# Which engine rounds the weights: ten roundings move from VectorE to ScalarE in a cross-attention kernel on eight cores

## The chip, the cores and the metric

The kernel runs on the 8 cores of one Trainium2 chip, one batch element per core, with no exchange between cores. The time is that of the slowest core in device microseconds. The engines of a core are TensorE (PE; its weight loads are PEld), VectorE (DVE), ScalarE (ACT), GpSimd (POOL) and SyncE (SP), which here issues all DMAs.

## The reference

For each of 8 elements, with 128 rows of x (512 wide) and 128 rows of context:

```
xn     = rmsnorm(layernorm(x)) * ln_weight
q      = xn @ w_q.T ; k = ctx @ w_k.T ; v = ctx @ w_v.T        # 32 heads of 128
score  = q k^T + position_bias, masked ; p = softmax(score)    # per head, 128 x 128
mid    = x + layernorm(x) + (p v) @ w_out.T
z      = layernorm(mid)
out    = mid + top-1 routed LoRA of z (8 experts, rank 16)
```

The four weight matrices are 4096 x 512 in float32, 33.5 MB together, and every core reads all of them.

## The kernel before

**Tiling.** The 32 heads are worked through in 8 groups of 4. Of each of the four weight matrices (letters k, q, v, o) a group needs four blocks of 128 x 512. Blocks are loaded in units: single blocks (128 x 512) in the first group and for the output weights of the last group but one, pairs (128 x 1024, 512 KB) everywhere else. `UNITS` lists the 72 units in the order in which TensorE uses them; `("v", g, 2, 2)` is the second half of the values' weights of group g. Units 0 to 11 are k, q, v of the first group; unit 5 is the second block of q, unit 9 the second of v, and unit 13 the second half of k of group 1.

**Rounding.** TensorE multiplies in fp32r, a rounded float32. To keep the precision, each operand is split into `high`, the rounded value, and `low`, the rest, and each product is made of three matmuls: high x high, high x low, low x high. So each unit is (1) loaded to one of 14 `raw` slots, (2) rounded to one of 8 `high` slots by a copy (`round_unit`: line 340 on ScalarE, 462 on VectorE), (3) given its `low = raw - high` by a subtraction (`low_unit`: line 468 on VectorE, and for units 2 and 6 of the first group line 290 on GpSimd), (4) used by TensorE. A raw slot is loaded anew when its `low` is made (the load of unit m waits for that of unit m - 14), a high slot is written anew when TensorE has used it (m - 8). The sets of line 84 say which engine makes the rounding; whatever isn't in a set is ScalarE's.

**Order.** All engines walk through one list, `STEPS`, and each has its own instructions queued in that order. For the middle groups it is:

```
k1 norm(g-1) k2 q1 q2 turn_p(g-1) turn_k(g) v1 heads(g-1) turn_q(g) v2 o1 scores(g) o2
```

A letter with 1 or 2 is the projection by the first or second half of that weight (o: the output product of group g-1). `scores` are the q k^T matmuls; behind them VectorE runs `shift_scores` (line 479: adds the masked bias, takes the row's maximum) and ScalarE four exponentials (`exps`, line 368). `norm` is VectorE's `norm_probs` (lines 485 to 489). `turn_p`, `turn_k`, `turn_q` are transposes on TensorE of the probabilities and of k and q, each followed by a copy on ScalarE (`probs_t` line 376; `k_t`, `q_t` line 363). `heads` is p v; ScalarE rounds it (`heads_high`, line 383), VectorE makes the rest (`low_heads`, line 494), and o needs both. ScalarE copies the projections out (`k_rows`, `q_rows` line 349; `values` line 356). `turn_q` waits for the copy `k_t`, since both transposes use one bank.

**How far ahead.** At the step of unit n an engine rounds, or subtracts, the units up to a distance ahead (line 88): 5 for the roundings and 4 for the subtractions from the middle on, less at the start. The engine's own roundings come just before the subtraction of the same unit on VectorE. In the last two groups the order differs: half of an output product is held back and two roundings stand ahead of `q_rows`.

GpSimd adds the mask to the bias of each group (line 284) when the bias has landed.

Of the kernel before, what the change touches and what calls it, by code (L numbers as in the profile page):

```python
# [80 lines left out]

POOL_HIGHS = set()
FIRST_POOL_HIGHS, FIRST_POOL_LOWS = set(), {2, 6}
DVE_HIGHS, FIRST_DVE_HIGHS = {("v", 2), ("o", 2)}, {5, 9, 13}

# [732 lines left out]
```

## Time and profile before

| what | value |
|---|---|
| median of 3 runs | 144.65 us (144.6 to 144.75) |
| profiled execution | 144.05 us |
| its span on the slowest core (core 0) | 142.2 us |
| spans of cores 0 to 7 | 142.2, 142.2, 140.8, 141.8, 140.8, 142.2, 140.9, 142.0 us |
| mean granted TensorE clock of the cores | 0.96 to 1.00 |
| busy on core 0 | TensorE 90%, VectorE 87%, ScalarE 68%, GpSimd 14% |
| HBM read | 36.73 MB, 260 GB/s over the span |

The times of all rows are in us from the start of the span of that core, unless ns is said. Matmuls are pipelined and their ends are modelled, so a full TensorE row isn't TensorE at its peak; where it stands still shows in the idle time before an instruction and in the distance of two equal places in successive groups. The granted clock on core 0 is 1.00 from 16.4 us to the end.

### The profile page before, as it was taken

Reading aid. Unit: us, or ns where it says so; the run is one execution under the profiler, and the core shown is the slowest. Engines: PE = TensorE matmul, PEld = TensorE weight load, DVE = VectorE, ACT = ScalarE, POOL = GpSimd, SP = SyncE. Lnnn points to the kernel's source line nnn. Section 1 sums busy time; section 2 is a strip of 40 time slices with the busy share of each in tenths; the row PEclk is TensorE's granted clock in tenths of the full one; section 3 lists DMA queues with packets and bytes.
Section 4 is the critical chain, followed back from the end, with each engine's and each line's share of the span. In section 5 each row is a group of like instructions: output and inputs, shape, how many; then the busy total and the mean of one; then the engine's idle time right before and its main releaser. Section 6 shows DMA issues by size and latency. Waiting matters only on the chain.

```text
span 142.2 us, 2146 instructions; the slowest of 8 cores (140.8 to 142.2 us)
## 1 busy us (share of the span) xinstructions
PE 128.5 (90%) x673; PEld 105.4 (74%) x673; DVE 123.2 (87%) x247; ACT 97.2 (68%) x192; POOL 19.2 (14%) x28
## 2 busy tenths in 40 slices
PE   5648999969999999998999999989999599999882
PEld 5525688658788988696888888868878488977870
DVE  0188999999979997999979997999799999799672
ACT  4264689887787878789569939890999069485340
POOL 3012440300030005000300030009400300000000
PEclk9985699999999999999999999999999999999999
DMA  3999999999999999999999999999999970000002
GB/s 83 195 306 305 315 325 301 350 366 329 314 347 340 320 280 335 312 312 354 335 356 328 351 328 346 309 292 311 321 336 329 317 289 23 5 0 0 0 0 74
DMA packets 12682, 37.13 MB, mean 261 GB/s; under 512 B 1664, under 2 KB 1920, under 8 KB 12672
## 3 DMA queue, kind: packets, MB, share of 16 engines
q1 hardware_dynamic: 12672, 37.00, 80.6%
q8 instruction: 5, 0.08, 0.2%
q14 instruction: 5, 0.04, 0.1%
HBM read 36.73 MB, written 0.26 MB: 260 GB/s over the span
## 4 chain that ended last, share of the span: by engine, by line
DVE 35%; PE 22%; DMA 17%; issue 12%; ACT 10%; SPq 1%; DVEq 0%; ACTq 0%
DVE low L468 23%; DMA raw<-in_weights 17%; ACT high L340 4%; ACT probs L368 4%; DVE high L462 4%; PE project_bank L631 3%; PE project_bank L633 3%; PE project_bank L632 3%; DVE heads_low L494 2%; PE out_bank L647 1%; PE score_bank L704 1%; PE heads_bank L727 1%; PE turn_bank L680 1%; DVE small L506 1%; PE out_bank L643 1%
## 5 line engine op out<-in xcount | busy, mean ns | idle before, releaser
L468 DVE TENSOR_TENSOR low<-raw,high 128x1024 fp32r<-128x1024 f32 (+1 forms) x70 | 82.4, 1206 | 7.6 <-ACT high L340 6.8
L340 ACT CAST high<-raw 128x1024 fp32r<-128x1024 f32 (+1 forms) x54 | 50.1, 948 | 8.7 <-DMA raw<-in_weights 8.7
L631 PE MATMUL project_bank<-high,ct_high 128*128 128x512 f32 x64 | 27.7, 433 | 3.4 <-DVE low L468 3.4
L633 PE MATMUL project_bank<-high,ct_low 128*128 128x512 f32 x64 | 25.8, 404 | 0.0
L632 PE MATMUL project_bank<-low,ct_high 128*128 128x512 f32 x64 | 25.7, 402 | 0.0
L368 ACT ACTIVATE probs<-probs,neg_max 128x128 f32<-128x128 f32 x32 | 12.5, 391 | 16.0 <-DVE neg_max L479 16.0
L284 POOL TENSOR_TENSOR probs<-bias_in,mask_add 128x512 f32<-128x512 f32 x8 | 12.0, 1495 | 80.7 <-DMA bias_in<-in_bias 77.3
L631 PEld LDWEIGHTS project_bank<-high,ct_high 128*128 128x128 f32 x64 | 12.4, 194 | 6.4 <-DVE low L468 4.6
L633 PEld LDWEIGHTS project_bank<-high,ct_low 128*128 128x128 f32 x64 | 12.4, 194 | 2.9
L631 PE MATMUL project_bank<-high,xt_high 128*128 128x512 f32 x32 | 13.0, 406 | 1.5 <-DVE low L468 1.4
L632 PEld LDWEIGHTS project_bank<-low,ct_high 128*128 128x128 f32 x64 | 12.5, 196 | 1.8
L633 PE MATMUL project_bank<-high,xt_low 128*128 128x512 f32 x32 | 12.5, 391 | 0.0
L632 PE MATMUL project_bank<-low,xt_high 128*128 128x512 f32 x32 | 12.5, 391 | 0.0
L647 PE MATMUL out_bank<-high,heads_low 128*128 128x512 f32 x28 | 9.5, 408 | 2.6 <-DVE heads_low L494 2.6
L643 PE MATMUL out_bank<-high,heads_high 128*128 128x512 f32 x28 | 11.7, 418 | 0.0
L462 DVE CAST high<-raw 128x1024 fp32r<-128x1024 f32 (+1 forms) x18 | 11.5, 641 | 0.0
L644 PE MATMUL out_bank<-low,heads_high 128*128 128x512 f32 x28 | 11.0, 392 | 0.0
L631 PEld LDWEIGHTS project_bank<-high,xt_high 128*128 128x128 f32 x32 | 6.1, 192 | 3.8 <-DVE low L468 2.6
L647 PEld LDWEIGHTS out_bank<-high,heads_low 128*128 128x128 f32 x28 | 4.9, 188 | 5.3 <-DVE heads_low L494 4.5
L704 PEld LDWEIGHTS score_bank<-k_t,q_t 128*128 128x128 f32 x64 | 8.3, 191 | 0.6
L727 PEld LDWEIGHTS heads_bank<-probs_t,values 128*128 128x128 f32 x64 | 8.3, 191 | 0.6
L704 PE MATMUL score_bank<-k_t,q_t 128*128 128x128 f32 x64 | 8.5, 275 | 0.0
(113 smaller groups left out, 179.6 us busy)
## 6 DMA issues: line engine op xcount, KB each, us to landing
raw<-in_weights SPq DMA_DIRECT2D x56, 512.0 KB, 18.0
raw<-in_weights SPq DMA_DIRECT2D x16, 256.0 KB, 7.7
bias_in<-in_bias SPq DMA_DIRECT2D x8, 256.0 KB, 17.7
router_sb<-in_router SPq DMA_DIRECT2D x1, 272.0 KB, 16.9
ct_in<-in_ctx_t SPq DMA_DIRECT2D x1, 256.0 KB, 3.1
x_in<-in_x SPq DMA_DIRECT2D x1, 256.0 KB, 5.6
lora_sb<-in_lora_b SPq DMA_DIRECT2D x1, 256.0 KB, 19.5
out<-y SPq DMA_DIRECT2D x2, 128.0 KB, 1.8
```

The costliest lines, as they stand in the source:

```text
L284: nc.gpsimd.tensor_tensor(probs[:, g % 2], bias_in[:, g % 2], mask_add[:].unsqueeze(1).to_broadcast([P, GH, S]), ALU.add).then_inc(bias_ma ...
L340: nc.scalar.copy(high[:, m % SPLIT_SLOTS, columns(m)], raw[:, m % RAW_SLOTS, columns(m)]).then_inc(act_high, 1)
L368: nc.scalar.activation(probs[:, g % 2, j, :], probs[:, g % 2, j, :], ACT.Exp, bias=neg_max[:, j:j + 1], scale=-1.0, accum_out=sums[:, j:j ...
L462: nc.vector.tensor_copy(high[:, m % SPLIT_SLOTS, columns(m)], raw[:, m % RAW_SLOTS, columns(m)]).then_inc(dve_high, 1)
L468: nc.vector.tensor_tensor(low[:, n, cols], raw[:, m % RAW_SLOTS, cols], high[:, n, cols].bitcast(F32), ALU.subtract).then_inc(dve_low, 1)
L631: nc.tensor.matmul(project_bank(w, g)[:], rows_high[:, c, :], w_high, start=(c == 0), stop=False)
L632: nc.tensor.matmul(project_bank(w, g)[:], rows_high[:, c, :], w_low, start=False, stop=False)
L633: last = nc.tensor.matmul(project_bank(w, g)[:], rows_low[:, c, :], w_high, start=False, stop=(c == C - 1))
L643: nc.tensor.matmul(out_bank[:], heads_high[:, g % 2, head(j)], w_high, start=(g == 0 and j == 0), stop=False)
L644: nc.tensor.matmul(out_bank[:], heads_high[:, g % 2, head(j)], w_low, start=False, stop=False)
L647: last = nc.tensor.matmul(out_bank[:], heads_low[:, g % 2, head(j)], w_high, start=False, stop=(g == NG - 2 and j == GH - 1))
L704: last = nc.tensor.matmul(score_place(j), q_t[:, head(j)], k_t[:, head(j)], start=True, stop=True)
```

## The change

The second halves of the values' weights (7 units of 1024 columns) and units 5, 9 and 13 are rounded by ScalarE instead of VectorE. Only the second halves of the output weights stay with VectorE. Each engine makes its roundings at the place that its own queue gives them, so on ScalarE they come 5 units ahead of TensorE and before the copies of the same step. Nothing else changes: the same units, slots, subtractions and transfers.

```
-DVE_HIGHS, FIRST_DVE_HIGHS = {("v", 2), ("o", 2)}, {5, 9, 13}
+DVE_HIGHS, FIRST_DVE_HIGHS = {("o", 2)}, set()
```

## Rows read from the trace of the kernel before

**Rows 1.** The page: busy time, DMA share in tenths, GB/s by slice; transfers.

```profile
PE 128.5 (90%) x673; PEld 105.4 (74%) x673; DVE 123.2 (87%) x247; ACT 97.2 (68%) x192; POOL 19.2 (14%) x28
...
DMA  3999999999999999999999999999999970000002
GB/s 83 195 306 305 315 325 301 350 366 329 314 347 340 320 280 335 312 312 354 335 356 328 351 328 346 309 292 311 321 336 329 317 289 23 5 0 0 0 0 74
...
raw<-in_weights SPq DMA_DIRECT2D x56, 512.0 KB, 18.0
```

**Rows 2.** Waits of TensorE, 30 to 131 us: total, times, longest.

```profile
PE out_bank L647 <- DVE heads_low L494: 2.6, 3, 1.6
```

**Rows 3.** Timeline of TensorE: start, duration, what, [idle before, releaser].

```profile
111.99 0.74 PE L647 MATMUL out_bank<-high,heads_low 128*128 128x512 f32 x2 [1.62 <-DVE heads_low L494]
```

**Rows 4.** Timeline of TensorE, the first matmul of `scores` in four groups.

```profile
67.28 0.39 PE L704 MATMUL score_bank<-k_t,q_t 128*128 128x128 f32 x2
...
81.35 0.27 PE L704 MATMUL score_bank<-k_t,q_t 128*128 128x128 f32 x1
...
96.34 0.27 PE L704 MATMUL score_bank<-k_t,q_t 128*128 128x128 f32 x1
...
112.57 0.27 PE L704 MATMUL score_bank<-k_t,q_t 128*128 128x128 f32 x1
```

**Rows 5.** Groups by line and form: count | busy us, mean ns | idle.

```profile
L340 ACT CAST high<-raw 128x1024 fp32r<-128x1024 f32 x41 | 42.7, 1053 | 4.2 <-DMA raw<-in_weights 4.1
...
L462 DVE CAST high<-raw 128x1024 fp32r<-128x1024 f32 x15 | 10.3, 686 | 0.0
```

**Rows 6.** Timeline of VectorE, 83 to 115 us.

```profile
83.93 0.28 DVE L479 CUSTOM_DVE_ANT_0 probs<-score_bank,probs 128x128 f32<-128x128 f32 x1
...
86.87 1.23 DVE L468 TENSOR_TENSOR low<-raw,high 128x1024 fp32r<-128x1024 f32 x1 [0.88 <-ACT high L340]
...
89.03 0.69 DVE L462 CAST high<-raw 128x1024 fp32r<-128x1024 f32 x1
...
99.01 0.28 DVE L479 CUSTOM_DVE_ANT_0 probs<-score_bank,probs 128x128 f32<-128x128 f32 x1
...
111.25 0.69 DVE L494 TENSOR_TENSOR heads_low<-heads_bank,heads_high 128x512 fp32r<-128x512 f32 x1
...
114.70 0.28 DVE L479 CUSTOM_DVE_ANT_0 probs<-score_bank,probs 128x128 f32<-128x128 f32 x1
```

**Rows 7.** Timelines of ScalarE and TensorE, 74 to 78 us.

```profile
74.76 1.05 ACT L340 CAST high<-raw 128x1024 fp32r<-128x1024 f32 x1 [1.26 <-DMA raw<-in_weights]
...
76.19 0.59 ACT L376 COPY probs_t<-probs_bank 128x512 f32<-128x512 f32 x1
...
77.25 0.38 PE L727 MATMUL heads_bank<-probs_t,values 128*128 128x128 f32 x2
```

**Rows 8.** Timelines: core 0 (TensorE), then core 2 (ScalarE, TensorE).

```profile
106.57 0.27 PE L727 MATMUL heads_bank<-probs_t,values 128*128 128x128 f32 x1
...
104.11 1.05 ACT L340 CAST high<-raw 128x1024 fp32r<-128x1024 f32 x1 [0.91 <-DMA raw<-in_weights]
...
106.23 0.35 PE L727 MATMUL heads_bank<-probs_t,values 128*128 128x128 f32 x1 [0.37 <-issue]
```

**Rows 9.** Tile `raw`: the issue at 84.2 us, ns and us to landing.

```profile
L247 SPq DMA_DIRECT2D raw<-in_weights x1: 604/604/604, 84.2 to 84.2; - x1
...
DMA to landing us min/median/max: 19.5/19.5/19.5
```

**Rows 10.** Timelines of ScalarE and TensorE near 121 us.

```profile
120.34 0.61 ACT L363 COPY k_t<-turn_bank 128x512 f32<-128x512 f32 x1
...
121.43 0.60 PE L680 MATMUL turn_bank<-ident,q_rows 128*128 128x128 f32 x4
```

**Rows 11.** Timelines of VectorE and TensorE, 27 to 30 us.

```profile
27.34 2.31 DVE L468 TENSOR_TENSOR low<-raw,high 128x1024 fp32r<-128x1024 f32 x1
...
29.70 0.50 PE L631 MATMUL project_bank<-high,xt_high 128*128 128x512 f32 x1 [1.43 <-DVE low L468]
```

## The prediction

> **What bounds the kernel now.** The page comes first [rows 1]. TensorE is busy for 128.5 us, VectorE for 123.2, ScalarE for 97.2, and the DMA engines are at nine tenths or more in nearly every slice until about 115 us. A weight transfer lands 18.0 us after its issue; at some 325 GB/s, about the middle of the slices, that is 5.9 MB or eleven units of 512 KB in flight. The transfers are a full queue, and asking earlier for a unit doesn't bring it much earlier. So three resources run close together, and busy shares don't say which of them a change relieves.
>
> The waits of TensorE between 30 and 131 us come next [rows 2]: it waited 2.6 us for `low_heads`, in three places. The longest stands in [rows 3], 1.62 us at 111.99. The third view is the beat of TensorE, from one group's `scores` to the next [rows 4]: 14.07 us from 67.28 to 81.35, then 14.99, then 16.23. The first turn held no wait, so 14.07 us is what a group costs TensorE, and 0.92 + 2.16 = 3.08 us of the last two turns are waits with the refill behind each. VectorE's own beat, from `shift_scores` to `shift_scores`, is 99.01 - 83.93 = 15.08 us and then 15.69 [rows 6]. From 81 to 113 us VectorE is the bound; between 67 and 81 us TensorE is; behind 113 us TensorE works through units that landed long before.
>
> **What the change removes and adds.** Ten roundings leave VectorE: seven of the values and unit 13 with 1024 columns, units 5 and 9 with 512. The narrow ones counted as half a wide one each (an estimate, a little low), that is nine wide ones: by [rows 5] 9 x 0.686 = 6.2 us off VectorE and 9 x 1.053 = 9.5 us onto ScalarE, 106.7 us in all, still less than the other two engines. The sum of work grows by 3.3 us; what counts is where it stands.
>
> **On VectorE, per group.** The removed instruction stands at 89.03, right behind `norm_probs`, and takes about 0.7 us of the queue. VectorE has one idle place per group, 0.88 us before 86.87, where it waits for ScalarE's four exponentials and one rounding [rows 6]. The new rounding comes behind that one in ScalarE's order, so this wait stays and nothing is added to it. ScalarE then has the half of the values done one rounding later, at 86.87 + 1.05 = 87.9, ahead of VectorE's 89.03. So the beat goes from 15.08 to about 14.4 us, still a little over TensorE's 14.07.
>
> **Between 30 and 77 us: nearly nothing.** TensorE's few waits here would go, but ScalarE is held by a transfer. At 74.76 it starts a rounding after 1.26 us of waiting for the data, only then come `q_rows` and, at 76.19, `probs_t`, which is done at 76.78; TensorE's `heads` starts at 77.25 [rows 7]. However fast VectorE becomes, that `heads` comes forward by 0.4 us at most. I take -0.4 us here, and nothing as the other bound.
>
> **Between 77 and 113 us: the gain.** Without the waits for VectorE the next limited `heads`, at 106.57 [rows 8], would come forward by 0.4, by the 0.92 us of the turn before, and by 0.26 us more (106.57 - 96.34 is 10.23 us; the same step of the turn without waits took 77.25 - 67.28 = 9.97): 1.6 us. But a second transfer limits there: the unit rounded ahead of that turn's `q_rows` was issued at 84.2 and took 19.5 us, so it landed at 103.7 [rows 9]. How long it takes from that landing to `heads`, when nothing else holds it, is seen on core 2 [rows 8]: the rounding starts at 104.11 after a wait for the data, `heads` at 106.23, 2.1 us later. On core 0 this gives 105.8, -0.8 us instead of -1.6. Then the wait at 111.99, the other 2.16 - 0.26 = 1.9 us of its turn, goes: `low_heads` began 111.25 - 99.01 = 12.24 us behind its `shift_scores`; with a lead of 1.9 us there and 0.7 in this turn it starts at 108.6 and ends at 109.3, when TensorE wants it (111.99 - 1.9 - 0.8 = 109.3). So -2.7 us at `scores`: 109.9 in place of 112.57.
>
> The lead of 1.9 us at 99.01 is a choice: three groups at 0.72 give 2.2, and ScalarE's `heads_high`, behind the landings of [rows 7], takes some of it; the bounds are 0.7 (one group's) and 2.9 us (four).
>
> **The tail: some of it is given back.** From those exponentials on, ScalarE goes without a gap to `k_t`, which ends at 120.95, 6.25 us behind VectorE's 114.70 [rows 6, 10]; with the added rounding 7.2. TensorE's `turn_q`, which waits for that copy, stands at 121.43: the slack is 0.48 us, and the rounding costs 0.95. So the tail lets through VectorE's lead at 114.70 less 0.47 us and no more, whatever TensorE gained before. The lead is 1.9 + 0.7 = 2.6 us, so 2.1 us come through; 0.6 of the 2.7 are given back. Late next is nothing: `heads` and `scores` of the last group follow on TensorE at their own pace.
>
> **The start.** ScalarE rounds unit 13 ahead of `q_t`, a table load and `values`, so `shift_scores` of group 0 and the rounding behind it come 0.3 to 0.8 us later. TensorE however stands still until 29.70, for a subtraction of 2.31 us at 27.34 [rows 11] where others take 1.23; it ran beside an addition of GpSimd. Moved back it overlaps less, and I take 0.2 us at 29.70, which the 1.5 us of waits that go before 77 us swallow. Bounds: a gain of 0.5 and a loss of 0.8 us there, neither of which passes the landing at 74.76.
>
> **Sum.** -2.1 us. The profiled execution took 144.05 us with a span of 142.2, and the median of the three runs, 144.65, is 0.6 above it. So 142.55, put at 142.6 us.
>
> The fully busy slices show 280 to 366 GB/s [rows 1]. The Trainium skill, "HBM Reference", Specifications (TRN2), puts a core's share at about 358 GB/s where both cores of a pair stream. The trace comes up to it in single slices and lies about a tenth below on the whole; by that page a fuller queue could still be served up to a tenth faster, and both landing limits would soften, which is the case (a) below.
>
> **Rivals.**
> (a) Transfers have room. For it: the rate swings between slices. Against: the DMA row shows no free tenth with eleven units in flight. If units land 1 us earlier, both limits go and VectorE's lead at 114.70 grows to its bound of 2.9 + 0.7 = 3.6 us; 3.6 - 0.47 = 3.1 come through: 141.5 us.
> (b) VectorE's lead stays smaller, since one of GpSimd's additions falls whole onto a subtraction where it doesn't now, 1.1 us as at 27.34 [rows 11]. Lead 1.5, gain 1.0: 143.6 us.
> (c) The lead is only one group's, 0.7 us, because VectorE now waits for ScalarE and the landings where its own roundings stood: gain 0.2, 144.4 us, no change that can be told.
> (d) The other sign: ScalarE's one queue. Below a lead of 0.47 us at 114.70 the rounding's 0.95 us comes out on TensorE at `turn_q`. With no lead it is 0.5 us, 145.1; and 145.9 if the first group's 0.8 us comes through as well. For it: ScalarE is held by landings already, and each of its copies now stands behind one more rounding. Against: even with 106.7 us of work ScalarE stands still for a quarter of the span, and most of that is free to absorb one rounding per group.
>
> **Chances.** Forecast 0.50, (a) 0.10, (b) 0.15, (c) 0.10, (d) 0.15. About 0.2%, 0.3 us, is what a measurement of this kernel can tell from no change. So faster 0.75, same 0.10, slower 0.15. The forecast's own range is 142.0 to 143.3. The range of 8 in 10 goes from (a) over (c) to a little short of the mild end of (d): 141.5 to 144.9 us.
>
> **What the profile after would show.** VectorE's beat at about 14.4 us from 84 us on; no wait of TensorE for `low_heads` near 112 us; `heads` near 76.9 and 105.8 right behind a `probs_t` that hangs on a landing; a new wait of half a microsecond before the `turn_q` of the last group; ScalarE waiting some 6 to 10 us less in sum for `shift_scores`; weight landings where they were. It is wrong if landings move with VectorE, if the first group pushes TensorE past 30.5 us for good, or if ScalarE's queue holds `probs_t` in a middle group where no landing does.

## The result, and the profile after

| | median | range |
|---|---|---|
| before, 6 runs | 144.62 us | 142.93 to 145.0 |
| changed kernel, 6 runs | 142.57 us | 141.71 to 142.96 |

The ratio of the changed kernel to the one before is 0.9888, with a 95% interval of 0.9847 to 0.9929: faster by 1.1%. Its profiled execution took 142.49 us, with spans of 138.9 to 140.7 us; the slowest is now core 2. Any kernel has some executions, here and below, in which one die shows a lower granted clock and the time is some per cent longer: the ratios leave them out, the medians count them.

The page of the changed kernel, core 2, the lines that answer to [rows 1], and ScalarE's roundings:

```profile
PE 128.3 (91%) x673; PEld 105.2 (75%) x673; DVE 117.7 (84%) x237; ACT 106.2 (76%) x202; POOL 18.6 (13%) x28
...
GB/s 98 126 337 320 308 326 333 345 333 335 327 327 326 331 292 334 320 346 323 333 337 324 336 337 327 304 315 303 337 327 347 312 340 105 9 0 0 0 0 75
...
L340 ACT CAST high<-raw 128x1024 fp32r<-128x1024 f32 (+1 forms) x64 | 59.7, 951 | 13.7 <-DMA raw<-in_weights 13.5
...
raw<-in_weights SPq DMA_DIRECT2D x56, 512.0 KB, 18.6
```

Compared on one core, VectorE is busy for 6.2 us less and ScalarE for 8.2 more on core 0, and for 4.5 less and 8.5 more on core 2. No slice moves more than 347 GB/s, and a unit takes 18.6 us to land in place of 18.0 on core 2 (18.2 in place of 18.0 on core 0). Unit 60, whose landing near 104 us the prediction took for a limit, was even asked for later on core 0, at 85.2 us in place of 84.2, and landed 18.1 us later in place of 19.5. This answers to [rows 9]:

```profile
L247 SPq DMA_DIRECT2D raw<-in_weights x1: 931/931/931, 85.2 to 85.2; - x1
...
DMA to landing us min/median/max: 18.1/18.1/18.1
```

The waits of TensorE from 30 to 131 us on core 2, which answer to [rows 2] (total, times, longest):

```profile
PE heads_bank L727 <- issue: 1.3, 2, 0.9
PE project_bank L631 <- DVE low L468: 1.0, 1, 1.0
PE probs_bank L714 <- DVE probs L489: 0.5, 1, 0.5
```

The wait for `low_heads` is gone. In its place TensorE stands still before `heads`. What that wait hangs on is seen in the timelines, first core 0 from 74 us on, which answers to [rows 7], then core 2 from 104 us on, which answers to [rows 8]:

```profile
74.62 1.05 ACT L340 CAST high<-raw 128x1024 fp32r<-128x1024 f32 x1 [1.56 <-DMA raw<-in_weights]
...
76.05 0.59 ACT L376 COPY probs_t<-probs_bank 128x512 f32<-128x512 f32 x1
...
76.73 0.35 PE L727 MATMUL heads_bank<-probs_t,values 128*128 128x128 f32 x1 [0.75 <-issue]
```

```profile
104.58 1.06 ACT L340 CAST high<-raw 128x1024 fp32r<-128x1024 f32 x1 [0.20 <-DMA raw<-in_weights]
...
106.70 0.35 PE L727 MATMUL heads_bank<-probs_t,values 128*128 128x128 f32 x1 [0.33 <-issue]
```

Both times ScalarE waits for a unit, rounds it, copies `q_rows` and `probs_t`, and `heads` starts 2.1 us behind the landing. On core 0 there is a third such place, which the prediction doesn't have: unit 52 landed at 89.1 us in place of 87.9, and ScalarE came from it without a pause to `heads_high`:

```profile
89.13 1.05 ACT L340 CAST high<-raw 128x1024 fp32r<-128x1024 f32 x1 [2.13 <-DMA raw<-in_weights]
...
92.46 0.61 ACT L383 CAST heads_high<-heads_bank 128x512 fp32r<-128x512 f32 x1
```

Now VectorE on core 0, which answers to [rows 6], and TensorE's `scores` between:

```profile
81.70 0.29 DVE L479 CUSTOM_DVE_ANT_0 probs<-score_bank,probs 128x128 f32<-128x128 f32 x1
...
82.56 1.80 DVE L468 TENSOR_TENSOR low<-raw,high 128x1024 fp32r<-128x1024 f32 x1
...
93.10 0.69 DVE L494 TENSOR_TENSOR heads_low<-heads_bank,heads_high 128x512 fp32r<-128x512 f32 x1 [0.93 <-ACT heads_high L383]
...
96.19 0.29 DVE L479 CUSTOM_DVE_ANT_0 probs<-score_bank,probs 128x128 f32<-128x128 f32 x1
...
108.50 0.69 DVE L494 TENSOR_TENSOR heads_low<-heads_bank,heads_high 128x512 fp32r<-128x512 f32 x1
...
110.08 0.38 PE L704 MATMUL score_bank<-k_t,q_t 128*128 128x128 f32 x2
...
111.39 0.28 DVE L479 CUSTOM_DVE_ANT_0 probs<-score_bank,probs 128x128 f32<-128x128 f32 x1
```

VectorE's beat is 14.49 us in place of 15.08 (the next one 15.20 in place of 15.69), and 0.93 us of it is spent waiting for ScalarE's `heads_high`: it is no longer late but early. It comes to 111.39 us 1.3 us behind `scores`, before it was 2.1. In the tail, which answers to [rows 10]:

```profile
117.86 0.61 ACT L363 COPY k_t<-turn_bank 128x512 f32<-128x512 f32 x1
...
118.96 0.60 PE L680 MATMUL turn_bank<-ident,q_rows 128*128 128x128 f32 x4
```

`k_t` ends at 118.47 and `turn_q` starts 0.49 us later, the same distance as before: the forecast wait isn't there. At the start, which answers to [rows 11]:

```profile
27.72 2.05 DVE L468 TENSOR_TENSOR low<-raw,high 128x1024 fp32r<-128x1024 f32 x1
...
29.82 0.50 PE L631 MATMUL project_bank<-high,xt_high 128*128 128x512 f32 x1 [1.16 <-DVE low L468]
```

The subtraction starts 0.38 us later, takes 0.26 less, and TensorE goes on 0.12 us later than before.

By core the spans before and after are 142.2, 142.2, 140.8, 141.8, 140.8, 142.2, 140.9, 142.0 and 139.8, 139.7, 140.7, 139.6, 139.7, 139.1, 139.6, 138.9 us. Five cores gain 2.2 to 3.1 us, cores 4 and 6 gain 1.1 and 1.3, core 2 gains 0.1. The gain isn't equal, and this is the first thing to explain.

### The profile page after: what moved, and what is told of

Read it like the earlier page. It is cut to its first block, busy times and chain, and to the rows that moved or that the text cites. A ratio compares the mean times of both kernels' runs of the same rounds, so it can differ in the third digit from the quotient of the medians.

```text
span 140.7 us, 2146 instructions; the slowest of 8 cores (138.9 to 140.7 us)
## 1 busy us (share of the span) xinstructions
PE 128.3 (91%) x673; PEld 105.2 (75%) x673; DVE 117.7 (84%) x237; ACT 106.2 (76%) x202; POOL 18.6 (13%) x28
## 2 busy tenths in 40 slices
DMA packets 12682, 37.13 MB, mean 264 GB/s; under 512 B 1664, under 2 KB 1920, under 8 KB 12672
## 4 chain that ended last, share of the span: by engine, by line
PE 53%; DVE 19%; DMA 7%; SPq 7%; ACT 6%; issue 5%; DVEq 0%
DVE low L468 14%; PE project_bank L633 8%; PE project_bank L632 8%; PE project_bank L631 8%; DMA raw<-in_weights 7%; SPq L247 5%; PE heads_bank L727 4%; PE out_bank L643 3%; PE out_bank L647 3%; PE out_bank L644 3%; PE score_bank L704 3%; PE turn_bank L680 3%; ACT high L340 3%; PE probs_bank L714 2%; ACT probs L368 2%
## 5 line engine op out<-in xcount | busy, mean ns | idle before, releaser
L340 ACT CAST high<-raw 128x1024 fp32r<-128x1024 f32 (+1 forms) x64 | 59.7, 951 | 13.7 <-DMA raw<-in_weights 13.5
L727 PE MATMUL heads_bank<-probs_t,values 128*128 128x128 f32 x64 | 8.7, 279 | 1.3 <-issue 1.3
L479 DVE CUSTOM_DVE_ANT_0 probs<-score_bank,probs 128x128 f32<-128x128 f32 x32 | 7.5, 285 | 0.0
## 6 DMA issues: line engine op xcount, KB each, us to landing
raw<-in_weights SPq DMA_DIRECT2D x56, 512.0 KB, 18.6
bias_in<-in_bias SPq DMA_DIRECT2D x8, 256.0 KB, 18.6
lora_sb<-in_lora_b SPq DMA_DIRECT2D x1, 256.0 KB, 18.1
```

The source lines that it names most:

```text
L340: nc.scalar.copy(high[:, m % SPLIT_SLOTS, columns(m)], raw[:, m % RAW_SLOTS, columns(m)]).then_inc(act_high, 1)
L727: last = nc.tensor.matmul(heads_bank[:, head(j)], values[:, g % 2, head(j)], probs_t[:, head(j)], start=True, stop=True)
```

## The experiments

There are twelve runs on three chips, four on each, and on each chip the kernel before ran beside them. Ratios are to the kernel before on the same chip. `v_only`, `first_three`, `all_scalar` and `copies_first_after` ran on chip A, `after_again`, `v_only_again` and the two with half the loads on chip B, the other four on chip C. `after_again` and `after_third` are the changed kernel.

**One: the values' halves alone, and the first three units alone.**

```
v_only:       DVE_HIGHS, FIRST_DVE_HIGHS = {("o", 2)}, {5, 9, 13}
first_three:  DVE_HIGHS, FIRST_DVE_HIGHS = {("v", 2), ("o", 2)}, set()
```

> Only the second halves of the values' weights are rounded by ScalarE; units 5, 9 and 13 stay with VectorE. Theory (the gain is made by VectorE's shorter beat from 77 us on, and the first group's shift is swallowed by the landings near 75 us): the whole gain, a ratio to the kernel before of 0.986 to 0.990, about 142.6 us. Rival (the first units matter, through an earlier start of the whole pipeline): at least 0.5 us slower than the full change, ratio 0.992 or more. Second rival (the first units cost, since scores of group 0 came later): ratio 0.984 or less.

> Only units 5, 9 and 13 go to ScalarE, the values' halves stay with VectorE. Theory: no gain, since VectorE's beat stays at 15.1 us from 81 us on and TensorE's wait for low_heads near 112 us stays: ratio 0.998 to 1.002. Rival (the start sets everything behind it): ratio 0.995 or less.

| chip | kernel | median | ratio | interval |
|---|---|---|---|---|
| A | v_only | 143.66 us | 0.9948 | 0.9918 to 0.9978 |
| A | first_three | 144.42 us | 1.002 | 0.9991 to 1.005 |
| B | v_only_again | 141.31 us | 0.9796 | 0.9756 to 0.9835 |
| B | after_again (the changed kernel) | 141.36 us | 0.9815 | 0.9761 to 0.9868 |
| C | after_third (the changed kernel) | 141.59 us | 0.9802 | 0.9744 to 0.9860 |

The first three units alone gain nothing, as expected. The values' halves alone gave less than expected on chip A, by which the rival would have been right; but the changed kernel wasn't beside it. So both went to chip B:

> The changed kernel, word for word, once more, to stand beside the runs of this call on one chip: a ratio to the kernel before of 0.985 to 0.995. If landings limit it, cores whose unit 60 lands later end later by the same amount, and its ratio is worse on a chip whose transfers are slower.

> Only the values' second halves moved, beside the changed kernel on the same chip. Theory (units 5, 9 and 13 are worth nothing, what happens ahead of 30 us is swallowed): within 0.3 us of the changed kernel. Rival (they help, since the first loads of raw slots come free earlier and all landings with them): 0.5 us or more slower than the changed kernel, with landings near 75 and 104 us later by as much.

There they are the same: 141.31 and 141.36 us. The rival falls; units 5, 9 and 13 are worth nothing that these runs can tell. What differed between the two rounds was the chip. Unit 60, the one that is rounded ahead of `q_rows` in the turn near 105 us, landed on the eight cores at these times (from the record of each load's semaphore), and the core ended at:

| kernel | unit 60 landed, cores 0 to 7 | span, cores 0 to 7 |
|---|---|---|
| v_only | 105.5 104.8 105.2 106.1 104.8 104.4 105.0 105.2 | 141.5 140.8 141.2 142.1 141.2 140.4 141.0 141.2 |
| v_only_again | 102.3 103.2 103.0 102.2 102.7 102.5 102.1 102.5 | 138.3 139.2 139.0 138.2 138.9 138.7 138.9 138.6 |
| changed kernel, first run | 103.3 103.4 104.6 103.6 103.7 103.1 103.6 102.9 | 139.8 139.7 140.7 139.6 139.7 139.1 139.6 138.9 |

Over the 24 cores of the three profiles of the changed kernel the end comes 36.0 to 36.6 us behind that landing, in the median 36.1, with a correlation of 0.93; over the 16 cores of `v_only` it is 0.99 (within a single profile of either, 0.74 to 0.97). In the kernel before the distance is 36.8 to 39.9 us and the correlation has the other sign. With the values' halves gone from VectorE, the end of most cores is a landing and 36 us. Where TensorE had no gap before that `heads`, as on core 1 of `after_again` (14.08 us from one `heads` to the next, 90.96 to 105.04), its own pace sets the end, and the distance is 36.3.

Was it the transfers that were slower on chip A? Unit 13 waits for no slot, and landed there at 22.0 us in the median of the cores of `v_only`, on chip B at 21.0 us. The kernel before, bound by VectorE, hardly saw the difference: its medians, over the runs that enter the ratios, are 144.2 us on chip A and 143.9 us on chip B, where `v_only` went from 143.66 to 141.31. There is one profile of each kernel per chip, so a difference between chips can't be told from one between hours.

**Two: is it VectorE that was late before, and why?** Cores 0 and 2 of the kernel before show the beginning of an answer (timelines of VectorE, then GpSimd; core 0 first):

```profile
81.69 2.30 DVE L468 TENSOR_TENSOR low<-raw,high 128x1024 fp32r<-128x1024 f32 x1
...
81.56 1.35 POOL L284 TENSOR_TENSOR probs<-bias_in,mask_add 128x512 f32<-128x512 f32 x1 [11.48 <-DMA bias_in<-in_bias]
```

```profile
83.97 1.46 DVE L468 TENSOR_TENSOR low<-raw,high 128x1024 fp32r<-128x1024 f32 x1
...
82.49 1.85 POOL L284 TENSOR_TENSOR probs<-bias_in,mask_add 128x512 f32<-128x512 f32 x1 [12.14 <-DMA bias_in<-in_bias]
```

On core 0 the addition ran from 81.56 to 82.91 us and VectorE's subtraction of 81.69 took 2.30 us in place of 1.22. GpSimd adds when its bias has landed; on cores 0, 1, 3, 5 and 7 it fell onto a whole subtraction twice, near 82 and 97 us, on cores 2, 4 and 6 the first came later, beside `shift_scores` and the beginning of a subtraction, at a price of 0.2, and the second cost 0.1 to 0.8. These are the three cores that ended at 140.8 and 140.9 us. The test takes the additions of groups 2 to 7 away:

```
+                if g >= 2:
+                    nc.gpsimd.memset(probs[:, g % 2, 0, 0:1], 0.0).then_inc(bias_masked, 1)
+                    return
```

> The kernel before without GpSimd's addition of bias and mask from group 2 on (a write of one column stands in its place, so the scores of those groups lack them); nothing else changed. Theory (part of VectorE's beat of 15.1 us is the 1.1 us by which its subtraction is held while GpSimd adds): VectorE's beat falls to 14.0 to 14.3 us, the wait for low_heads near 112 us goes for the most part, and the time falls by 1.5 to 2.8 us, as much as by the change itself. Rival (the overlap only marks a pause that would come anyway): within 0.4 us of the kernel before.

142.64 us, ratio 0.9874 (0.9826 to 0.9922): the kernel before, with its ten roundings on VectorE and only GpSimd quieter, gains 1.3%. That is as much as the change gained in the result, but on this chip the changed kernel has 141.59 us and 0.9802 (0.9744 to 0.9860), so quiet gives some two thirds of what the change gives beside it. Its subtractions on core 0, and two successive `shift_scores`:

```profile
L471 DVE TENSOR_TENSOR low<-raw,high 128x1024 fp32r<-128x1024 f32 x56 | 67.8, 1236 | 7.0 <-ACT high L343 6.4
```

```profile
83.47 0.29 DVE L482 CUSTOM_DVE_ANT_0 probs<-score_bank,probs 128x128 f32<-128x128 f32 x1
...
97.46 0.28 DVE L482 CUSTOM_DVE_ANT_0 probs<-score_bank,probs 128x128 f32<-128x128 f32 x1
```

The mean subtraction is 1.236 us where it was 1.298, and VectorE's beat is 13.99 us where it was 15.08. TensorE's waits for `low_heads` behind 68 us fall from 2.1 to 0.5 us on that core. So VectorE was late because of its own work and the hold by GpSimd together, and relief of either kind helps.

**Three: the rest of VectorE's roundings.**

```
all_scalar:   DVE_HIGHS, FIRST_DVE_HIGHS = set(), set()
```

> ScalarE rounds every unit, the second halves of the output weights too. Theory (VectorE is no longer the bound with the values' halves gone; landings and what stands behind them in ScalarE's queue are): no further gain over the changed kernel, and 0.3 to 1.5 us of loss to it from the longer ScalarE queue, 142.9 to 144.1 us, with new waits of TensorE for the copies k_t or probs_t. Rival (VectorE's beat still sets the end): 0.7 us per group less once more and about 1.4 us faster than the changed kernel, 141.2 us.

143.48 us, 0.9941 (0.9913 to 0.9968), on chip A, where `v_only` had 143.66: no further gain, and no clear loss either. On core 2 the new wait is the forecast one, TensorE for `probs_t`:

```profile
PE heads_bank L727 <- ACT probs_t L376: 1.2, 1, 1.2
```

It stands near 35 us, early enough to be made up by the time of the late landing. Its eight cores end 35.9 to 36.2 us behind unit 60.

**Four: fewer bytes.** From unit 28 on only half of each wide unit is loaded:

```
+                n, cols = (1, slice(0, COLS)) if m >= 28 else (n, columns(m))
```

> The changed kernel, but from unit 28 on only the first 512 columns of each unit of 1024 are loaded; the rest of the slot keeps older data, so part of the weights is wrong and about 40% of the bytes aren't moved. Theory (landings hold heads near 77 and 106 us): both gaps go, the beat of TensorE is 14.1 us throughout, all cores end within 0.5 us of each other, 1.0 to 2.2 us earlier than the changed kernel beside it. Rival (it is VectorE or ScalarE that holds them): within 0.4 us of the changed kernel.

> The kernel before with the same cut in the loads from unit 28 on. Theory (the kernel before is held by VectorE's beat of 15.1 us from 81 us on, not by transfers): no gain, 0 to 0.5 us from the kernel before, waits for low_heads near 96 and 112 us as they are. Rival (transfers were the bound of both kernels): a gain of 1 us or more here too.

26.64 MB were moved in place of 37.13, 28% less and not the 40% of the expectation. 143.32 us, 0.9941 (0.9910 to 0.9973), and 148.61 us, 1.0284 (1.0243 to 1.0326). Both theories missed: with much less to transfer both kernels are slower than with all of it, the changed one by 2 us and the one before by about 4. TensorE no longer waits for `heads` on any core behind 60 us, so that half of the expectation held. But core 0 of the kernel before shows this (VectorE, then GpSimd, then TensorE's waits from 67 to 131 us):

```profile
90.44 3.46 DVE L469 TENSOR_TENSOR low<-raw,high 128x1024 fp32r<-128x1024 f32 x2
...
91.50 1.32 POOL L285 TENSOR_TENSOR probs<-bias_in,mask_add 128x512 f32<-128x512 f32 x1 [12.63 <-PE probs_bank L715]
92.78 1.46 POOL L328 TENSOR_TENSOR router_part<-router_sb 128x136 f32<-128x136 f32 x1
94.19 0.93 POOL L329 TENSOR_TENSOR router_part<-router_sb 128x136 f32<-128x136 f32 x1
```

```profile
PE out_bank L648 <- DVE heads_low L495: 4.9, 3, 1.8
```

The bias lands earlier too. GpSimd then waits for `turn_p` instead, starts at one fixed place of the group, in the middle of VectorE's subtractions, and in that group pulls the router's additions on to them. VectorE's beat there is 15.8 and 16.2 us in place of 15.1 and 15.7, which is what the holds add, and `low_heads` is late in three groups running. On the changed kernel the wait is 2.1 us in sum. Core 0 ends 2.5 us later by this than in the full kernel. The slowest cores have a second loss. On cores 1, 4 and 7, after the last of these waits (1.8 to 1.9 us long), TensorE's granted clock fell to 0.5, the 1.2 GHz level, for 3.4 us; on the five others, whose waits were as long, it stayed at 1.00. Core 1 and, for comparison, core 0, from 116.5 to 119.8 us (the clock stands before the last two figures, matmuls in the first brackets):

```profile
116.50:119.80 3.30, 3.30 (x12) 2.78 (x11) 3.27 (x13) 2.34 (x10) 0.00 (x0) 0.54 0.00 0
...
116.50:119.80 3.30, 3.30 (x16) 2.73 (x15) 3.20 (x16) 2.84 (x11) 0.00 (x0) 1.00 0.00 0
```

These three cores end at 146.9, 146.0 and 145.5 us, the others at 144.1 to 144.7. So these runs moved several things at once, and can't measure the landings' share alone; what they show is that on core 0 the new place of GpSimd's additions cost more than fewer bytes gave.

**Five: placing the addition.** The changed kernel, with GpSimd also waiting for the scores of the group before:

```
+                    pool.wait_ge(scores_done, 2 * g - 1)
```

> The changed kernel, but from group 2 on GpSimd's addition also waits for the first scores of the group before, so that it falls on shift_scores and the beginning of one subtraction rather than wherever its data land. Theory (landings, not VectorE, limit the changed kernel on most cores, so VectorE's relief is worth little now): 0 to 0.5 us faster than the changed kernel. Rival (the overlaps still set the end): 1 us or more faster.

141.87 us, 0.9838 (0.9782 to 0.9893), beside 141.59 us for the changed kernel on chip C: no difference. This is inconclusive, since the additions stayed where they were: they start at 68.2, 81.2 and 97.4 us on core 2, in the changed kernel at 68 to 70, 81 to 84 and 96 to 99 on its cores; except once on core 2 the bias landed later than the new wait ended.

> The changed kernel, word for word, as the one to compare with on this chip. Ratio to the kernel before 0.980 to 0.994, set by how late unit 60 lands on this chip's slowest core.

**Six: copies ahead of the rounding that waits.** On ScalarE the rounding due at the second half of q is put behind `k_t`:

```
+                    if step[0] == "q" and step[1] and UNIT_NO[step] == LAST_UNIT_NO[step[:2]]:
+                        late, due = due, []
...
+                    if step[0] == "turn_k" and step[1]:
+                        for m in late:
+                            round_unit(m)
```

> The changed kernel, but on ScalarE the rounding that is due at the second half of q stands behind the copies q_rows, probs_t and k_t instead of ahead of them, in groups 1 to 7. Theory (what is left between 75 and 107 us is a landing that holds probs_t by standing ahead of it in one queue): TensorE's gaps before heads near 77 and 106 us go, 1.1 and 0.6 us, and the end comes 0.5 to 1.6 us earlier, 141.0 to 142.1 us. Rival (the landing limits as such, since the unit is needed soon anyway): the gaps reappear before low or heads_low and the time stays within 0.3 us of the changed kernel.

143.57 us, 0.9938 (0.9905 to 0.9971), on chip A, the same as `v_only` there. The gaps near 77 and 106 us are gone on all cores, but core 0 shows what took their place (ScalarE, then TensorE's wait between 100 and 115 us):

```profile
107.51 1.05 ACT L340 CAST high<-raw 128x1024 fp32r<-128x1024 f32 x1 [1.25 <-DMA raw<-in_weights]
108.46 0.58 ACT L383 CAST heads_high<-heads_bank 128x512 fp32r<-128x512 f32 x1
```

```profile
PE out_bank L648 <- ACT heads_high L383: 1.3, 1, 1.3
```

The next unit's landing now holds `heads_high`, the next copy in the queue. So on chip C both roundings were put behind the copies, with GpSimd's extra wait from experiment five:

> The changed kernel with GpSimd's addition placed as in the run before, and with ScalarE's copies ahead of the roundings that wait for a landing in both places: q_rows, probs_t and k_t ahead of the one due at the second half of q, heads_high and q_t ahead of the one due at the first half of v. Theory (the landings hold TensorE only through ScalarE's order): the gaps near 77, 91 and 106 us and the wait for heads_high near 109 us go, 0.8 to 1.8 us faster than the changed kernel. Rival (the unit that lands late is itself needed by then): the wait comes back at a low of that unit and it stays within 0.4 us.

142.48 us, 0.9878 (0.9830 to 0.9925), beside 141.59 us: 0.9 us slower than the changed kernel. Core 6, its slowest: VectorE, TensorE, and the stretch behind them (PE busy is the first figure behind the length):

```profile
65.41 1.23 DVE L475 TENSOR_TENSOR low<-raw,high 128x1024 fp32r<-128x1024 f32 x1 [1.39 <-ACT high L341]
...
67.29 0.50 PE L654 MATMUL out_bank<-high,heads_low 128*128 128x512 f32 x1 [1.24 <-DVE heads_low L501]
```

```profile
67.40:109.00 41.60, 41.60 (x226) 35.68 (x227) 37.96 (x75) 35.45 (x67) 8.80 (x6) 1.00 1.00 328
```

From 67.4 to 109 us TensorE has no gap at all, with the DMA share at 1.00 as ever: so ahead of 109 us the landings had held it through ScalarE's order only. What it costs stands once at 67 us, where the distance of the roundings goes from 4 units to 5: the postponed roundings pile up behind the copies, VectorE waits 1.39 us for one, and `low_heads` behind that subtraction is 1.24 us late, on every core. A version that postpones from the next group on only wasn't run, so whether it beats the changed kernel is open.

## Why the prediction was right, and where it wasn't

The time, 142.57 us against 142.6, agrees better than its steps do.

- **What bounds the kernel before.** Right: TensorE's 3.1 us of waits in the last two turns were VectorE's lateness. Relief of VectorE in another way (`no_mask_before`) gives 1.3% where the change beside it gives 2.0%, and relief of the start alone gives none.
- **VectorE's beat, 14.4 us.** 14.49 on core 0, but the agreement is luck. The rounding's 0.7 us went as forecast. 1.1 of the 15.08 us were GpSimd's hold on one subtraction, which the prediction mentions only for the start and as rival (b); it went out of this beat too, since its place moves with VectorE's lead. In return came 0.93 us of waiting for `heads_high`, behind the landing of 89.1 us that the prediction doesn't have. What was forecast as the pace of VectorE's own work is a pace with a landing in it.
- **The landing near 75 us, -0.4 us.** `heads` came at 76.73 in place of 77.25: -0.5.
- **The landing near 104 us, -0.8 us.** It landed at 103.3 in place of 103.7, 2.1 us later came `heads`, at 105.48 in place of 106.57: -1.1, of which 0.4 is that the landing itself came earlier.
- **The wait at 111.99 goes, 109.9 at `scores`.** Gone; 110.08.
- **The tail gives back 0.6 us.** This step failed. The term that was mis-sized is VectorE's lead at 114.70: 2.6 us were forecast, 3.3 measured (111.39). The rule beside it (the tail lets through the lead less 0.47) asks for 2.8 us then, more than TensorE's own 2.5, so nothing was given back. The lead was larger because of GpSimd's holds: two of 1.1 us at 82 and 97 us and one of 0.6 at 112, all ahead of a `shift_scores`, became one of 0.6 at 82.56, which only shortened a wait for ScalarE (0.30 us in place of 0.88), and some of 0.1 to 0.3 near 99 and 102. ScalarE waited 5.7 us in sum for `shift_scores` in place of 16.0, a little more relief than the 6 to 10 us forecast. Core 0 gained 2.4 us, not 2.1.
- **The start, 0.2 us.** 0.12, swallowed, and `first_three` at 1.002 confirms that it is worth nothing.
- **Which core is the slowest.** The prediction spoke of core 0 alone and took the others to follow. Core 2 had fewer of GpSimd's holds before and more of them after (on its wide subtractions between 30 and 116 us they add up to 1.7 us, then 4.8), a unit 60 that landed last (104.1, then 104.6), and gained 0.1 us. The kernel's time now is core 2's: 140.7 against the 139.8 of core 0. So the profiled executions differ by 1.56 us only (144.05 and 142.49). The medians differ by 2.05, and the half microsecond between is the scatter from run to run, which the profiles don't explain. The forecast of 142.6 thus met its number by two errors against each other: a gain on core 0 put too low, and a slowest core that was another.
- **Rival (a)**, transfers with room: no. Landings on core 0 were near where they had been (74.6 for 74.7, 89.1 for 87.9, 103.3 for 103.7). No slice of this trace came to the 358 GB/s of the Trainium skill's "HBM Reference", Specifications (TRN2); the highest was 347, where the trace before had one slice of 366, above it. **Rival (b)** has the right mechanism. On core 0 its sign is wrong, since the holds there became shorter; on core 2, now the slowest, they grew. Whether they set its end isn't shown: TensorE waited there for landings, not for VectorE, behind 61 us. **Rival (d)**, ScalarE's one queue, shows in `copies_mask_after` and `all_scalar` as a wait, but here not as a loss.

## What to carry to other kernels

If three engines are close together, look at each core and ask which events its end follows: here a beat of VectorE before, and one landing plus 36 us after. An engine that waits in order for a landing passes that wait on to everything queued behind it, so what can be gained by relieving another engine is read from the first copy behind such a wait. And compare a part of a change with the whole on the same chip: the changed kernel was 1.1% faster than the one before in the result and 1.9% and 2.0% on chips B and C, with intervals that just overlap, and a part on one chip looks smaller or larger than the whole on another.

## What the runs showed of the hardware

- A VectorE subtraction of two 128x1024 float32 tiles takes 1.22 us alone and 2.30 us where GpSimd's addition of 128x512 ran beside it (1.35 us). Taking six of these additions away sped an eight-core kernel up by 1.3%.
- 28% fewer bytes made the kernel before 2.8% slower: on core 0 those additions fell onto subtractions and VectorE's beat grew from 15.1 to 15.8 us.
- Of eight cores that had each waited 1.8 to 1.9 us at one place of that kernel (`half_loads_before`, 114 us), three then showed a granted TensorE clock of 0.5, the 1.2 GHz level, for 3.4 us. They ended at 145.5 to 146.9 us, the others at 144.1 to 144.7.
- The same weights landed at 102.1 to 103.2 us on chip B and at 104.4 to 106.1 us on chip A (unit 60, `v_only`, one profile each), 2.5 us of 105, and the kernel's time moved by 2.35 us.
